# A Trainium2 layer kernel: host-tiled bias, loads ahead of stores, abelian bias on VectorE, last expert summed on TensorE, norm by tiles

### What does this kernel compute?

```python
wave = (x @ wave_w.T + wave_b).reshape(B, L, H, 2)
freq = 1 + sigmoid(wave[..., 0]) * 15
offs = tanh(wave[..., 1])[..., None] * freq[..., None] + freq[..., None] * taps
pos = clip(arange(L)[None, :, None, None] + offs, 0, L - 1)
gathered = lerp(x_by_head, floor(pos), pos - floor(pos))
kmat = (x @ kernel_w.T + kernel_b).reshape(B, L, H, 64)
w = take_along_axis(kmat, bins(offs), axis=3)
x = layernorm(x + einsum("blhs,blhsd->blhd", w, gathered).reshape(B, L, C) @ out_w.T)
...
xn = layernorm(x) * ln_g + ln_b
abel = gelu(xn @ abel_w + abel_b)
wdense = softmax_of_top2(xn @ gate_w_moe + gate_b_moe)
moe = sum_e wdense[e] * (gelu(xn @ w1[e] + b1[e]) @ w2[e] + b2[e])
nonabel = moe @ (expm(gens[0]) @ expm(gens[1]) @ expm(gens[2]))
g = sigmoid(concat(abel, nonabel) @ mix_w + mix_b)
x = layernorm(x + x + abel * (1 - g) + nonabel * g)
...
q, k, v = split_heads(x @ qkv_w.T + qkv_b)            # 16 heads of 8 channels
x = layernorm(x + (softmax(q @ k.T / sqrt(8)) @ v) @ proj_w.T + proj_b)
...
combine = softmax_of_top2(x @ Wg)
x = layernorm(x + sum_e combine[e] * ((silu(x @ W1[e]) * (x @ W2[e])) @ W3[e]))
```

### What does the change do?

- The kernels' bias comes from the host tiled over 128 partitions and is loaded straight into `kb`; its matmul with `top_row`, the copy by ScalarE and the memsets for it go.
- `xe`, `xc`, `xd` and `xd_prev` are loaded ahead of the stores of the kernels, rather than between the stores and the reads of `skew`.
- The abelian bias is added by VectorE in place of two one-row matmuls on TensorE.
- The last expert's output is summed on TensorE: the rotation multiplies `acc` and the last `eo_part` into the same PSUM sums, and VectorE's last add goes.
- GpSimd splits the gated experts' weights behind the maxima of the attention, no longer ahead of `base`.
- In the attention, scores of pairs 1, 3, 5 and 7 are issued earlier, most fillers become `warm_rounded` (fp32r, 256 columns, one instruction), the sums of the first heads are copied by VectorE in place of ScalarE, and one projection uses another bank.
- The last norm adds, and takes its statistics, tile by tile.

The hunks that only declare names, or only rearrange the host's packing, are left out.

```diff
@@ -306,19 +306,18 @@
...
                 sp.dma_start(dst, src).then_inc(in_first, 16)
-            sp.wait_ge(bias_set, 1)
-            sp.dma_start(bias_rows[0:1, :], rows_d[:, ROWS["kernel_b"]]).then_inc(in_bias, 16)
-            sp.dma_start(kw[:], kernel_w).then_inc(in_k, 16)
+            sp.dma_start(kw[:], kernel_w[:, 0:NK]).then_inc(in_k, 16)
             sp.dma_start(cst[:], grid).then_inc(in_grid, 16)
+            sp.dma_start(kb[:], kernel_w[:, NK:]).then_inc(in_bias, 16)
             sp.dma_start(flat(gs[:]), gens).then_inc(in_gens, 16)
             sp.dma_start(pack[:], pack_d).then_inc(in_pack, 16)
+            for dst, src in ((xe[:], x_ends), (flat(xc[:]), x_coarse)):
+                sp.dma_start(dst, src).then_inc(in_rows, 16)
+            for dst, src in ((flat(xd[:]), x_now), (flat(xd_prev[:]), x_prev)):
+                sp.dma_start(dst, src).then_inc(in_x, 16)
             for n in range(NT):
...
                 sp.dma_start(kd[n], kst[n][:].rearrange("p h k -> p (h k)")).then_inc(k_stored[n], 16)
-            for dst, src in ((flat(xd[:]), x_now), (flat(xd_prev[:]), x_prev)):
-                sp.dma_start(dst, src).then_inc(in_x, 16)
-            for dst, src in ((flat(xc[:]), x_coarse), (xe[:], x_ends)):
-                sp.dma_start(dst, src).then_inc(in_rows, 16)
             for n in range(NT):
@@ -344,15 +343,13 @@
...
             nc.gpsimd.memset(ones_row[:], 1.0)
-            nc.gpsimd.memset(top_row[:], 0.0).then_inc(pool_step, 1)
-            pool.wait_ge(pool_step, 1)
-            nc.gpsimd.memset(top_row[0:1, :], 1.0)
             nc.gpsimd.memset(eps_cols[:, 0:1], EPS)
...
             nc.gpsimd.memset(zero_col[:], 0.0).then_inc(consts_set, 1)
+            nc.gpsimd.memset(warm_round[:].bitcast(F32), 0.0)
             nc.gpsimd.memset(flat(mxx[:].rearrange("p t g s c -> p (t g) (s c)")), 0.0)
             nc.gpsimd.memset(flat(va[:].rearrange("p t h d -> p (t h) d")), 0.0).then_inc(pool_step, 1)
-            pool.wait_ge(pool_step, 2)
+            pool.wait_ge(pool_step, 1)
             nc.gpsimd.memset(va[:, :, :, HD:HD + 1], 1.0).then_inc(va_set, 1)
@@ -423,9 +420,7 @@
...
-            for j in range(E // PAIR):
-                split3(j)
-            pool.wait_ge(pool_step, 3)
+            pool.wait_ge(pool_step, 2)
             pool.wait_ge(abel_done, 1)
@@ -441,6 +436,9 @@
...
                 nc.gpsimd.tensor_tensor(rest, m, top_, ALU.add).then_inc(max_set, 1)
+
+            for j in range(E // PAIR):
+                split3(j)
@@ -560,8 +557,6 @@
...
             last.then_inc(wave_ready, 1)
-            pe.wait_ge(in_bias, 16)
-            nc.tensor.matmul(K_BIAS, top_row[:], bias_rows[:], start=True, stop=True).then_inc(kb_ready, 1)
             pe.wait_ge(in_k, 16)
@@ -657,9 +652,8 @@
...
                 for t in range(NT):
-                    nc.tensor.matmul(ABEL[:, t * C:(t + 1) * C], xnT[:, t * P:(t + 1) * P], pack[:, PACK["abel_w"]],
-                                     start=True, stop=False)
-                    last = nc.tensor.matmul(ABEL[:, t * C:(t + 1) * C], ones_row[:], row_s[:, ROWS["abel_b"]], start=False, stop=True)
+                    last = nc.tensor.matmul(ABEL[:, t * C:(t + 1) * C], xnT[:, t * P:(t + 1) * P], pack[:, PACK["abel_w"]],
+                                            start=True, stop=True)
                 last.then_inc(abel_ready, 1)
@@ -687,10 +681,13 @@
...
             down(E - 1)
-            pe.wait_ge(added, E - 1)
+            pe.wait_ge(added, E - 2)
             pe.wait_ge(chain_done, CHAIN)
             for t in range(NT):
-                nc.tensor.matmul(MOE[:, t, :], acc[:, t * P:(t + 1) * P], rot[:], start=True, stop=True)\
+                nc.tensor.matmul(MOE[:, t, :], acc[:, t * P:(t + 1) * P], rot[:], start=True, stop=False)
+            pe.wait_ge(eo_used, E)
+            for t in range(NT):
+                nc.tensor.matmul(MOE[:, t, :], eo_part[(E - 1) % 2][:, t * P:(t + 1) * P], rot[:], start=False, stop=True)\
                     .then_inc(moe_ready, 1)
@@ -700,10 +697,12 @@
...
                 g, which = n // 2, 1 - n % 2
-                if n in (4, 5, 7):
-                    pe.wait_ge(qk_done, 7 if n == 7 else n - 3)
+                if n in (4, 5):
+                    pe.wait_ge(qk_done, n - 3)
                 if n == 6:
                     pe.wait_ge(v_done, 1)
+                if n == 7:
+                    pe.wait_ge(max_added, 1)
                 at = APACK["wqk"].start + (which * NG + g) * P
@@ -725,6 +724,8 @@
...
                     pe.wait_ge(qk_done, 4)
+                elif g == 1:
+                    pe.wait_ge(qk_done, 2 * NG)
                 else:
@@ -754,7 +755,7 @@
...
                 if g == 2:
-                    pe.wait_ge(os_done, 1)
+                    pe.wait_ge(os_first, 1)
                 for tk in range(NT):
@@ -765,7 +766,7 @@
...
-                pe.wait_ge(os_done, half + 1)
+                pe.wait_ge(os_done if half else os_first, 1)
                 pe.wait_ge(s_used, NH // 2 - 1)
@@ -806,69 +807,77 @@
...
+            def warm_rounded(pair, count):
+
+                if pair >= 2:
+                    pe.wait_ge(s_used, pair - 1)
+                for _ in range(count):
+                    nc.tensor.matmul(S_PAIR[pair % 2][:, 1, 0:L], warm_round[:, 0:P], warm_round[:], start=True, stop=True)
+
             idle(2, IDLE_EARLY)
...
                 project(n)
-            idle(3, IDLE_EARLY)
+            idle(1, IDLE_EARLY)
             scores(0)
+            scores(1)
             project(4)
-            scores(1)
             project(5)
...
             last.then_inc(v_ready, 1)
-            warm_in(2, 5)
+            warm_in(2, 4)
             project(6)
+            warm_in(2, 1)
             maxima(0)
             scores(2)
+            scores(3)
             scores_by_key(0)
...
             project(7)
-            scores(3)
-            warm_in(4, 3)
             scores_by_key(2)
-            warm_in(4, 2)
+            warm_rounded(4, 3)
             scores_by_key(3)
+            warm_rounded(4, 8)
             scores(4)
-            warm_in(5, 4)
             scores(5)
             maxima(1)
+            warm_rounded(6, 2)
             scores_by_key(4)
...
             values(0)
-            warm_in(6, 2)
+            warm_rounded(6, 2)
             scores_by_key(6)
...
             scores_by_key(7)
-            warm_in(7, 5)
+            warm_rounded(7, 3)
+            scores(7)
             maxima(2)
...
             values(1)
-            scores(7)
-            warm_in(8, 2)
+            warm_rounded(8, 2)
             scores_by_key(10)
-            warm_in(8, 2)
+            maxima(3)
+            warm_rounded(8, 2)
             scores_by_key(11)
+            scores_by_key(12)
             rows_by_token(0)
-            warm_in(8, 3)
-            maxima(3)
-            scores_by_key(12)
             scores_by_key(13)
+            warm_rounded(8, 3)
+            scores_by_key(14)
+            warm_rounded(8, 3)
+            scores_by_key(15)
+            by_channel(0)
+            values(2)
+            idle(1, IDLE_LATE)
+            values(3)
             rows_before()
-            values(2)
-            scores_by_key(14)
-            by_channel(0)
-            scores_by_key(15)
             projected(0)
-            idle(3, IDLE_LATE)
-            values(3)
-            idle(3, IDLE_LATE)
             rows_by_token(1)
@@ -988,8 +997,6 @@
...
             nc.scalar.activation(par[:, TMP], waves[:, :, H0:], ACT.Tanh).then_inc(waves_done, 1)
-            act.wait_ge(kb_ready, 1)
-            nc.scalar.copy(kb[:], K_BIAS).then_inc(kb_copied, 1)
             act.wait_ge(in_grid, 16)
@@ -1072,8 +1079,8 @@
...
                 if e == E // PAIR + 2:
-                    act.wait_ge(abel_ready, 1)
-                    nc.scalar.activation(flat(abel[:]), ABEL, ACT.Gelu).then_inc(abel_done, 1)
+                    act.wait_ge(abel_sum, 1)
+                    nc.scalar.activation(abel[:], abel[:], ACT.Gelu).then_inc(abel_done, 1)
             act.wait_ge(zs_ready, 1)
@@ -1118,12 +1125,9 @@
...
                 exponentials(h)
-                if h == 2:
+                if h == 1:
                     part(7)
-                if h == NH // 2 + 1:
-                    sums_of_heads(0)
-                if h == NH - 2:
-                    channels_copied(0)
+            channels_copied(0)
             sums_of_heads(1)
@@ -1222,7 +1226,6 @@
...
-            nc.vector.memset(bias_rows[:], 0.0).then_inc(bias_set, 1)
             v.wait_ge(waves_done, 1)
@@ -1231,7 +1234,7 @@
...
                 if n == 0:
-                    v.wait_ge(kb_copied, 1)
+                    v.wait_ge(in_bias, 16)
                 nc.vector.tensor_tensor(kst[n][:].rearrange("p h k -> p (h k)"), K_OUT[n], kb[:], ALU.add).then_inc(k_copied, 1)
@@ -1312,11 +1315,16 @@
...
                                                ALU.add, ALU.mult).then_inc(eo_used, 1)
-                if e >= 1:
```

(50 more changed lines are left out.)

### What does the profiler show before the change?

One profiled execution on the slowest core, in us unless ns is written; L12 is line 12 of the kernel. 1 busy time (PEld: TensorE's weight loads), 2 busy tenths in 40 slices (PEclk: granted clock), 3 DMA queues, 4 the chain that ended last, 5 costly groups with the idle time before them and its releaser, 6 DMA issues.

```text
span 157.9 us, 2915 instructions; the slowest of 8 cores (150.2 to 157.9 us)
## 1 busy us (share of the span) xinstructions
PE 142.0 (90%) x1117; PEld 119.5 (76%) x1117; DVE 88.4 (56%) x214; ACT 77.8 (49%) x168; POOL 55.0 (35%) x71
## 2 busy tenths in 40 slices
PE   7999469988998999999999888998988998999990
PEld 6669469877877978888897677866756676999980
DVE  1159579989901454245459664873842015585464
ACT  3296085795573667334554057444544456322351
POOL 7049479978000007999997002101101000000000
PEclk9999955999999999999999999999999999999998
DMA  4928999970000393000000002500000000000001
GB/s 45 281 110 160 244 357 325 322 256 3 4 4 0 135 259 143 0 0 0 0 4 0 0 0 58 212 0 2 0 4 0 2 0 0 4 0 0 4 0 33
DMA packets 4194, 11.73 MB, mean 74 GB/s; under 512 B 570, under 2 KB 1602, under 8 KB 4052
## 3 DMA queue, kind: packets, MB, share of 16 engines
q1 hardware_dynamic: 4180, 11.54, 24.4%
HBM read 10.88 MB, written 0.66 MB: 73 GB/s over the span
## 4 chain that ended last, share of the span: by engine, by line
PE 73%; DVE 9%; ACT 8%; DMA 4%; issue 3%; SPq 2%; POOL 0%; DVEq 0%; POOLq 0%
PE bank L552 11%; PE bank L641 8%; PE bank L894 8%; PE bank L904 5%; DMA skew<-kd 4%; PE bank L633 4%; PE bank L534 3%; PE bank L745 3%; PE bank L628 3%; PE bank L708 3%; PE bank L761 3%; PE bank L567 2%; PE bank L457 2%; PE bank L458 2%; DVE rot L1180 2%
## 5 line engine op out<-in xcount | busy, mean ns | idle before, releaser
L552 PE MATMUL bank<-warm_rows 128*128 128x128 f32 x232 | 34.1, 297 | 1.0 <-POOL warm_rows L345 1.0
L552 PEld LDWEIGHTS bank<-warm_rows 128*128 128x128 f32 x232 | 31.2, 209 | 3.7 <-issue 1.2
L641 PE MATMUL bank<-hT,wf 128*128 128x256 f32 x64 | 15.1, 381 | 0.3 <-DVE eo_part L1313 0.3
L1101 ACT ACTIVATE pt<-bank 128x512 f32<-128x512 f32 x16 | 9.0, 594 | 11.4 <-PE bank L745 11.4
L1054 ACT ACTIVATE hT<-bank,pack 128x256 f32<-128x256 f32 x32 | 12.9, 475 | 1.1 <-PE bank L633 0.7
L641 PEld LDWEIGHTS bank<-hT,wf 128*128 128x128 f32 x64 | 11.7, 190 | 1.9 <-DVE eo_part L1313 0.5
L1379 DVE TENSOR_REDUCE mx<-bank 128x4 f32<-128x1024 f32 x8 | 9.6, 1220 | 3.0 <-PE bank L720 2.9
L1148 ACT ACTIVATE silu<-bank 128x512 f32<-128x512 f32 x8 | 4.8, 595 | 11.4 <-PE bank L894 11.4
L457 PE MATMUL bank<-gs,pack 128*128 128x128 f32 x30 | 6.8, 313 | 3.7 <-ACT Rk L966 3.7
L894 PE MATMUL bank<-xnh,high 128*128 128x256 f32 x32 | 9.7, 303 | 0.1
L424 POOL TENSOR_TENSOR low<-raw,high 128x1024 fp32r<-128x1024 f32 x4 | 9.5, 2382 | 0.3
(11 more groups left out here) (241 smaller groups left out, 332.3 us busy)
## 6 DMA issues: line engine op xcount, KB each, us to landing
wf<-in_w_jobs SPq DMA_DIRECT2D x8, 512.0 KB, 8.8
raw<-in_w_jobs SPq DMA_DIRECT2D x4, 512.0 KB, 7.4
w3s<-in_w SPq DMA_DIRECT2D x1, 1024.0 KB, 6.1
apack<-in_apack_d SPq DMA_DIRECT2D x1, 718.5 KB, 13.8
kd<-kst SPq DMA_DIRECT2D x2, 256.0 KB, 2.1
xc<-in_x_coarse SPq DMA_DIRECT2D x1, 512.0 KB
skew<-kd SPq DMA_DIRECT2D x8, 60.1 KB, 5.5
pack<-in_pack_d SPq DMA_DIRECT2D x1, 477.5 KB, 6.4
```

Of the source, the lines that this page charges most:

```text
L552: nc.tensor.matmul(place, warm_rows[:], warm_rows[:], start=True, stop=True)
L641: last = nc.tensor.matmul(EO[e % 2], w2(e, k), hT[e % 2][:, k, :], start=(k == 0), stop=(k == KF - 1))
L1101: nc.scalar.activation(flat(pt[h % 8][:]), ST_PS[h % 2], ACT.Exp, scale=float(HD) ** -0.5)\
```

### How fast was the old version?

| | us |
|---|---|
| time, median of 3 runs (lowest to highest) | 160.11 (159.96 to 160.55) |
| the profiled execution's own time | 159.79 |
| its span on the slowest core, core 2 | 157.9 |
| spans of the 8 cores | 150.2 to 157.9 |
| TensorE busy on core 2 | 142.0 (90%) |
| VectorE, ScalarE, GpSimd busy | 88.4, 77.8, 55.0 |
| fillers (232 instructions, line 552) | 34.1 |

### What was expected?

TensorE was taken to bound the experts, and a chain of TensorE work with fillers the attention. Gather 4.2, experts 1.7, attention 2.4 and last norm nothing sum to 8.3, from 160.1 to 151.8 us, range 148.0 to 156.0.

### Faster or slower?

New time over old: 1.0235, so slower.

| | before | changed |
|---|---|---|
| time, median (lowest to highest) of 19 executions each | 159.97 (156.87 to 160.55) | 161.59 (160.71 to 162.28) |
| ratio, 95% interval | | 1.0235 (1.0187 to 1.0282) |
| spans of the 8 cores | 150.2 to 157.9 | 157.7 to 159.4 |
| mean granted clock by core | 0.974 to 1.000 | 0.912 to 0.922 |
| TensorE busy, slowest core | 142.0 (90%) | 144.2 (90%) |

The changed kernel is slower by 1.6 us by the medians. The ratio takes only executions near the fastest of each kernel, and the kernel before had two near 157 us, so it is larger than the ratio of the medians, 1.010. Both say slower; the forecast was 151.8 us.

What follows compares the result with a forecast made beforehand.

Steps and rivals of the forecast that it cites:

- The attention: Attention stage: 37 fp32 fillers become seven and 28 fp32r ones, 3.2 us less, some of it turning into waits; 2.4 us gained.
- The gather: Gather stage: read-back of the kernels earlier, 2.0 us, and a clock that stays up, 2.0 to 2.2; 4.2 us gained.
- The experts: Experts stage: one-row bias matmuls 0.83, a wait of 0.34 and about 0.5 of VectorE's last add go; 1.7 us gained.
- The splitting behind the maxima: GpSimd's splitting beside VectorE's short operations, in the slower case only: delays attention's end and the first gated matmuls by 3 us.
- The last norm by tiles: Last norm, added and taken tile by tile: claimed to gain nothing.
- The strongest way to the other side: Stores land 2 us later, clock still falls, splitting delays by 3: 161 us; slower by over 0.5% was given 0.02.

### Why was the prediction wrong?

The prediction was 151.8 us, a gain of 8.3, and the kernel lost 1.6 (161.6 against 160.0). The main cause is one step that was left out of the sum: a hole (a pause of TensorE) which the change opens in the middle of the attention, and the half clock that follows it.

**The cause.** The change put two fillers behind the second `maxima`. They write into the scores' bank and so wait until VectorE has reduced the scores there. TensorE stands still for 1.65 us near 105 us on all eight cores, and on the slowest from 108 to about 128.5 us its granted clock is 0.50, the lower of its two levels (1.2 and 2.4 GHz). Sixteen instructions of `values` then take 1.86 us instead of 1.00, and the stage 39.60 us instead of the 30.84 which it takes with the hole filled. With twelve fillers that wait for nothing in their place the kernel took 153.3 us, with the two simply left out 153.9, against 161.6. One wait for the same reduce put into the kernel before, with its dense fp32 fillers, cost it 4.4 us by the medians (164.6 against 160.2) and about 3.0 over the executions near the fastest, where the longer wait by itself is 1.1; there the clock fell on four of eight cores. The Trainium skill, "TensorE: Matmul & The Clock Gate", section "HAM oscillation — how this bites in real kernels", describes a matmul kernel whose pauses between bursts, of 3 to 5 us, send the array back to half rate. These runs agree in kind, with 0.50 granted, but here a hole of 1.65 us was enough.

**The attention, forecast 2.4 gained, measured 4.85 lost: fillers counted by their time alone.** This is the step that failed. The prediction summed what the new fillers save, 3.2 us, and took off 0.8 because some of it "turns into waits". It never asked where a filler must itself wait, nor what such a wait does to the clock. The kind of filler was not at fault: with fp32r fillers in the kernel before, the clock stayed up and the time was 158.4 us against 159.9; with fp32 fillers in the changed kernel's places the hole and the fall stayed, at 162.7 us. Without the fall the term would have been right, or low: on the chain the stage is 3.9 us shorter than before with the hole filled (30.84 against 34.75) and 4.8 with the two fillers left out (29.98). By the times, 155.9 with the attention's old orders against 153.3 with the new ones and the hole filled, it is 2.6. The prices in the sum were both low. An fp32 filler had been put at 0.22 us; the 28 of them between the matmuls of the old order take 7.65 us on the chain, 0.27 each. An fp32r filler had been put at 0.12, the price of an fp32r matmul of the gated experts; 44 of them in the same places take 6.61, 0.15 each.

**What the sum would have been worth without the hole.** With the hole filled the slowest core's span is 149.9 us against 157.9, a gain of 8.0 where 8.3 was forecast. That is near by luck: on that chain the gather gives 2.0 and not 4.2, the attention 3.9 and not 2.4, the experts 2.3 and not 1.7. By the times the gain is 6.6 us (153.3 against 159.9).

**The gather, forecast 4.2, measured 1.2.** Two things were counted: 2.0 for an earlier read-back of the kernels from memory, and 2.2 for a clock that stays up behind it. The read-back lands only 1.4 us earlier (19.06 against 20.42). The two stores are issued earlier, at 8.1 and 9.8 us against 9.8 and 11.2, but with the loads now ahead of them they take 5.4 us to land instead of 2.1, while the read-back behind them takes 2.4 instead of 5.5. That the loads hold the stores up fits these figures; no run isolated it. And the 2.2 us for the clock did not come at all: between 18 and 24 us the mean granted clock is 0.50 to 0.72 on all eight profiled cores of the changed kernel, and before it had fallen on five of eight. The prediction took it that an earlier read-back would keep the clock up. TensorE resumes with these rows of the timeline, on the slowest core of the kernel before:

```profile
21.27 0.79 PE L457 MATMUL bank<-gs,pack 128*128 128x128 f32 x2 [3.69 <-ACT Rk L966]
```

and of the changed kernel:

```profile
19.92 0.80 PE L455 MATMUL bank<-gs,pack 128*128 128x128 f32 x2 [3.69 <-ACT Rk L975]
```

The pause is 3.69 us in both, as the fillers ahead of it moved up by the same 1.35 us. The next sixteen filler instructions take 3.60 us against 3.42. The premise was not baseless. On core 0 of the kernel before the read-back was there by 14.80 us, the pause at the same place is 0.27 us, and the clock stays at 1.00:

```profile
15.66 0.49 PE L457 MATMUL bank<-gs,pack 128*128 128x128 f32 x2 [0.27 <-ACT Rk L966]
```

The change did not bring it that early on any profiled core; the pauses are 2.42 to 3.69 us. Nor does the length of the pause alone decide: cores 5 and 6 of the kernel before kept the clock across 2.88 and 2.94 us, its core 1 lost it behind 2.33. The change puts no work into the pause; whether that would keep the clock was not tested.

**The experts, forecast 1.7, measured 2.25.** Right in mechanism, a little low. The two one-row bias matmuls had been priced at 0.83, their own slots. Without them the two matmuls that remain run faster too: the four slots took 1.55 us, and the remaining two take 0.45. The wait of 0.34 ahead of the last down projections went, and the sum of the last expert on TensorE costs nothing, since the first two rotation matmuls run while VectorE still works. That VectorE is free there fits with GpSimd's splitting having moved away. The row of VectorE's timeline in the kernel before:

```profile
82.94 2.40 DVE L1180 TENSOR_TENSOR rot<-rot,pack 128x128 f32<-128x128 f32 x1
```

and in the changed kernel:

```profile
80.94 0.29 DVE L1184 TENSOR_TENSOR rot<-rot,pack 128x128 f32<-128x128 f32 x1
```

The same operation on two SBUF tensors took 2.40 us beside GpSimd's subtractions and 0.29 us without them. The Trainium skill, "SBUF — State Buffer", section "SBUF: two separate sides", says that VectorE operations with two SBUF inputs and GpSimd's take turns on a shared pair of ports; the trace agrees, but no run isolated it. It was mostly off the path, as TensorE was busy meanwhile; its part on the path was the wait of 0.34 us ahead of the last down projections, which ended with VectorE's work behind it.

**The splitting behind the maxima, feared as a cost: none.** With it moved and the attention in its old order that stage took 34.73 us, as long as before (34.75), and the first gated experts did not wait.

**The last norm by tiles, forecast nothing:** 24.57 against 24.52 us from the attention's norm to the last write.

**The strongest way to the other side** named stores that land 2 us later, a clock that still falls in the gather, and the splitting as the cause of a loss, and gave 161 us. The number is near the measured one by luck. The clock did still fall in the gather and the stores took longer to land, but that stage still gained 1.2 us; the splitting cost nothing; and the half clock in the attention is in neither sum.

### What carries over to other kernels?

Ask of every filler what it waits for. One that writes a place which another engine still reads is no filler where the pause is caused by that engine; give it a bank that is free then, or leave it out. Before the time of matmuls is summed at full clock, list TensorE's new waits and their lengths: here one of 1.65 us cost about 8 us, five times itself.

### What did the runs show that was not expected?

- A pause of 1.65 us in a stretch that is otherwise nearly full is enough for half clock, and the low clock can stay for 20 us (core 1 of the changed kernel) although TensorE is 91 to 100% busy in every 4 us of it. On one core of the kernel before with the hole, which ended there at 109 us, the clock was back by 116 us; on another, with the hole ending at 112, it stayed low until about 130 us. What sets its length was not settled.
- The hole is not the only thing that lowers the clock in this stage. With the two waiting fillers left out, two of eight cores were at half clock for about three microseconds near 115 us, without any pause above 0.52 us from 100 us on.
- The same hole acts on some cores and not on others of one execution (spans of 154.4 to 166.4 us), so one profile of one core does not acquit an order.
- Eight fp32r fillers of 256 columns take 1.15 us, 0.144 each, and the fp32r matmuls of the gated experts 0.118 each (twelve in 1.42). Two fp32 fillers between real matmuls take 0.64, though ten instructions in a row (five fillers) had been read as 0.11 each. A filler's price has to be read from fillers, in groups of the size that is used.
